# A feature-interaction kernel: where a chunk's last low part is made, and the order of loads in the first chunk

### Which function is being tuned?

```python
e = jnp.stack([tbl_0[ids[:, 0]], ..., tbl_38[ids[:, 38]]], axis=1)   # 512 x 39 x 16
for idx, (W, b) in enumerate(params):                                # three layers, 128 outputs
    z = relu(jnp.einsum('bhd,bkd,hks->bsd', x0, xk, W) + b[None, :, None])
    if idx != n_layers - 1:
        xk = z[:, :64, :]; direct.append(z[:, 64:, :])
    else:
        direct.append(z)
logit = jnp.sum(jnp.concatenate(direct, axis=1), axis=-1)
h = jnp.concatenate([logit, dense_ctx], axis=1)
h = relu(h @ W_top1 + b_top1); h = relu(h @ W_top2 + b_top2); y = h @ W_top3
```

### What does the change do?

The low part of the last group of a body is made by VectorE inside the next body, behind that body's first (double) product; the last body still makes its own at its end. In the first chunk the fixed rows are loaded ahead of the replicated tiles, both kinds shared between two queues; the last two parts (tiles 14 to 19) are issued only when the part with tiles 7 to 9 has landed; and the products of layer 1 are made one group at a time. VectorE's work on the weights of layers 1 and 2 starts only when chunk 0 is gathered.

```diff
--- before.py
+++ after.py
@@ -128,6 +128,7 @@
 GATHERS = {1: 1, 6: 9}
 assert sum(GATHERS.values()) == GB
 LOW_LAG = 1
+LATE = (LOW_DVE, STACKED, ALONE)
 
 
 COUNTED = {
@@ -287,9 +288,9 @@
                 engine.dma_start(dst, src.unsqueeze(1).broadcast_to([n, COPIES, entries * D])) \
                     .then_inc(x0_written, 16)
 
-        def load_same(engine, c):
-
-            for p, n, row in ANCHORS:
+        def load_same(engine, c, runs=ANCHORS):
+
+            for p, n, row in runs:
                 src = x0_rows[bass.ds(c, 1), row:row + 1, 0:N]
                 src = bass.AP(src.tensor, src.offset, [[N, n], [1, N]])
                 engine.dma_start(x0_same[p:p + n, :], src).then_inc(same_loaded, 16)
@@ -343,6 +344,7 @@
 
         block = ctx.enter_context(nc.Block())
         WRITES = 2
+        HELD = 5
 
         @block.sync
         def _(sp):
@@ -351,9 +353,13 @@
             sp.dma_start(w0b_sb, w0b).then_inc(w0_loaded, 16)
             write_x0(sp, 0)
             sp.wait_ge(x0_written, 16 * WRITES)
-            for part, loaded in zip(FIRST_PARTS, first_loaded):
+            load_same(sp, 0, ANCHORS[0::2])
+            load_replicated(sp, 0, 0, FIRST_PARTS[0], first_loaded[0])
+            for q in range(1, len(FIRST_PARTS)):
+                if q == HELD:
+                    sp.wait_ge(first_loaded[q - 2], 32)
                 for e in range(2):
-                    load_replicated(sp, 0, e, part, loaded)
+                    load_replicated(sp, 0, e, FIRST_PARTS[q], first_loaded[q])
             sp.wait_ge(x0_written, 16 * WRITES * 2)
             sp.wait_ge(x0_ready, 1)
             load_same(sp, 1)
@@ -422,11 +428,14 @@
 
         @block.vector
         def _(dve):
+            def paired(c, index):
+                return index in PAIRED and not (isinstance(c, int) and c == 0)
+
             def multiply(c, index):
 
 
                 layer, t, n, (p, *_), _ = BODY[index]
-                pair = index in PAIRED
+                pair = paired(c, index)
                 slots = product(index, p, n)
                 if pair:
                     n += BODY[index + 1][2]
@@ -455,6 +464,7 @@
                                         axis=AX.X, op=ALU.add).then_inc(logit2_ready, 1)
 
             def make_low(c, index):
+                index %= len(BODY)
                 if index in STACKS:
                     dve.wait_ge(stack_rounded, count("stacked", c, index))
                     at = STACKS.index(index)
@@ -469,7 +479,11 @@
                     dve.wait_ge(first_loaded[q], 32)
 
             def body(c, indices):
+
                 late = []
+                if not (isinstance(c, int) and c < 1):
+                    late = [(c - 1, i - len(BODY)) for i in range(len(BODY) - LOW_LAG, len(BODY))
+                            if BODY[i][4] in LATE]
                 for index in indices:
                     layer, t, n, _, kind = BODY[index]
                     if layer == 1:
@@ -490,26 +504,27 @@
                                 dve.wait_ge(rep_loaded[q], 32 * (c + 1))
                     if index == STARTS[2]:
                         while late:
-                            make_low(c, late.pop(0))
+                            make_low(*late.pop(0))
                         dve.wait_ge(xk1_ready, c + 1)
                     if kind == LOW_DVE:
                         while late:
-                            make_low(c, late.pop(0))
-                    if index - 1 not in PAIRED:
+                            make_low(*late.pop(0))
+                    if not paired(c, index - 1):
                         wait_slot(dve, c, index)
-                        if index in PAIRED:
+                        if paired(c, index):
                             wait_slot(dve, c, index + 1)
                         multiply(c, index)
-                    if kind in (LOW_DVE, STACKED, ALONE):
-                        late.append(index)
-                    while late and late[0] <= index - LOW_LAG:
-                        make_low(c, late.pop(0))
+                    if kind in LATE:
+                        late.append((c, index))
+                    while late and late[0][1] <= index - LOW_LAG:
+                        make_low(*late.pop(0))
                     if index == 8 and not (isinstance(c, int) and c == 0):
                         logits2(c - 1)
                     if index == N1 + N0 + 3:
                         logits01(c)
-                for index in late:
-                    make_low(c, index)
+                if isinstance(c, int) and c in (-1, C - 1):
+                    while late:
+                        make_low(*late.pop(0))
 
             everything = range(len(BODY))
 
@@ -520,6 +535,7 @@
             for n_taken, index in enumerate(WEIGHT_ORDER):
                 layer, t, n, (p, *_), kind = BODY[index]
                 if index == 0:
+                    dve.wait_ge(gather_done[0], 16 * GB)
                     dve.wait_ge(w1_loaded, 16)
                 if index == N1 + N0:
                     dve.wait_ge(w2_loaded, 16)
@@ -732,7 +748,8 @@
                                          w_sb[layer][0:p, t:t + n, :], ACT.Copy).then_inc(w_rounded, 1)
             act.wait_ge(biases_loaded, 16 * 7)
             act.wait_ge(x0_written, 16 * WRITES)
-            load_same(act, 0)
+            load_same(act, 0, ANCHORS[1::2])
+            load_replicated(act, 0, 1, FIRST_PARTS[0], first_loaded[0])
             copy_same(0)
             for index in LAYER0:
                 if index in SPLIT + STACKS:
```

### Where does the old version spend its time?

How to read it: one execution, slowest core, us unless ns; L and a number is a source line. 1 busy time by engine, 2 the same in 40 slices (tenths; PEclk the granted TensorE clock), 3 DMA queues, 4 the chain that set the end, 5 groups by cost and what they waited for, 6 DMA issues and landing times.

```text
span 665.1 us, 7215 instructions
## 1 busy us (share of the span) xinstructions
PE 608.6 (92%) x1916; PEld 358.2 (54%) x1916; DVE 571.7 (86%) x507; ACT 303.2 (46%) x374; POOL 462.2 (69%) x293
## 2 busy tenths in 40 slices
PE   0077999999999999999999999999999999999998
PEld 0034555556565655555665655556565656555554
DVE  3175899999999999999999999999999999999660
ACT  3023555435444645445445545444354545454223
POOL 6516768686877878686878878686869878726250
PEclk9987999999999999999999999999999999999999
DMA  6799797876949395867859394958859493942000
GB/s 223 164 202 202 151 205 144 185 153 145 204 97 216 78 223 104 200 137 164 185 117 219 83 220 88 211 116 181 169 137 211 88 222 75 221 95 67 1 0 0
DMA packets 28431, 98.13 MB, mean 148 GB/s; under 512 B 8033, under 2 KB 16993, under 8 KB 20354
## 3 DMA queue, kind: packets, MB, share of 16 engines
q1 hardware_dynamic: 21252, 93.54, 64.0%
q0 software_dynamic: 5120, 1.32, 2.0%
q10 hardware_dynamic: 2046, 3.13, 1.4%
HBM read 94.14 MB, written 3.84 MB: 147 GB/s over the span
## 4 chain that ended last, share of the span: by engine, by line
PE 55%; DVE 15%; POOL 14%; issue 6%; ACT 5%; DMA 4%; DVEq 1%; SPq 0%; ACTq 0%; POOLq 0%
PE z L569 25%; DVE products L442 13%; POOL low L341 10%; PE z L580 9%; PE z L575 7%; PE z L577 7%; POOL gathered L391 4%; ACT high L673 3%; PE z L559 2%; DMA x_same<-x_rows 1%; PE d_products L633 1%; DVE d_products L442 1%; PE z L563 1%; PE z L562 1%; ACT xk L657 1%
## 5 line engine op out<-in xcount | busy, mean ns | idle before, releaser
L341 POOL TENSOR_TENSOR low<-products,high 128x1024 fp32r<-128x1024 f32 x128 | 303.4, 2389 | 138.3 <-ACT high L673 137.8
L442 DVE TENSOR_TENSOR products<-x_rep,xk 128x1024 f32<-128x1024 f32 (+1 forms) x256 | 331.4, 1346 | 17.2 <-ACT xk L657 16.7
L569 PE MATMUL z<-products,w_whole 128*128 128x512 f32 x640 | 301.1, 601 | 37.9 <-DVE products L442 37.9
L673 ACT ACTIVATE high<-products 128x1024 fp32r<-128x1024 f32 x128 | 135.2, 1058 | 187.6 <-DVE products L442 170.9
L569 PEld LDWEIGHTS z<-products,w_whole 128*128 128x128 f32 x640 | 121.9, 191 | 143.8 <-issue 127.8
L391 POOL DMA_INDIRECT gathered<-in_tables,rows_sb x160 | 158.1, 988 | 44.5 <-issue 42.1
L575 PE MATMUL z<-high,w_high 128*128 128x512 f32 x352 | 184.7, 525 | 2.5 <-ACT high L673 2.5
L577 PE MATMUL z<-high,w_low 128*128 128x512 f32 x352 | 139.0, 395 | 0.0
L580 PE MATMUL z<-low,w_high 128*128 128x512 f32 x352 | 114.3, 406 | 13.1 <-POOL low L341 11.3
L575 PEld LDWEIGHTS z<-high,w_high 128*128 128x128 f32 x352 | 67.0, 190 | 40.8 <-issue 24.7
L577 PEld LDWEIGHTS z<-high,w_low 128*128 128x128 f32 x352 | 66.9, 190 | 37.7 <-issue 27.1
(11 more groups left out here) (41 smaller groups left out, 154.8 us busy)
## 6 DMA issues: line engine op xcount, KB each, us to landing
x_rep<-x_rows SPq DMA_DIRECT2D x60, 768.0 KB, 15.0
x_rep<-x_rows SPq DMA_DIRECT2D x62, 512.0 KB, 8.0
x_rows<-gathered SPq DMA_DIRECT2D x15, 225.0 KB
x_rep<-x_rows SPq DMA_DIRECT2D x8, 384.0 KB, 13.8
x_rep<-in_w ACTq DMA_DIRECT2D x2, 1280.0 KB, 9.7
gathered<-in_tables,rows_sb POOLq DMA_INDIRECT x160
x_same<-x_rows SPq DMA_DIRECT2D x15, 78.0 KB
x_rep<-x_rows SPq DMA_DIRECT2D x4, 256.0 KB, 4.9
```

Of the source, the lines that this page charges most:

```text
L341: ops.tensor_tensor(low[0:p, slot, 0:n, :], product(index, p, n), high[0:p, slot, 0:n, :].bitcast(fp32), ALU.subtract).then_inc(low_by[kin ...
L442: nc.vector.tensor_tensor(slots, rep, row.unsqueeze(1).broadcast_to([p, n, N]), ALU.mult).then_inc(made, 1 + pair)
L569: mm = nc.tensor.matmul(out, w_whole[0:p, at, i, :], product(index, p, n)[:, i, :], start=(first and i == 0), stop=(last and i == n - 1))
L673: nc.scalar.activation(high[0:p, slot, 0:n, :], product(index, p, n), ACT.Copy).then_inc(rounded, 1)
```

### What were the times without the change?

| what | value |
|---|---|
| time, median of 3 runs | 665.04 us (664.86 to 666.28) |
| the profiled execution | 666.94 us, span 665.1 us |
| TensorE matmuls busy | 608.6 us, 92% |
| VectorE busy | 571.7 us, 86% |
| ScalarE busy | 303.2 us, 46% |
| GpSimd busy | 462.2 us, 69% |
| DMA, mean | 148 GB/s |
| from the first double product of one chunk to that of the next | 272.76 to 309.81 us |

### What was predicted before the run?

The prediction took TensorE to set the pace in repeated chunks, but not alone: GpSimd's low parts came late. From 665.0 us it subtracted 11 us (boundaries) and 5.6 us (opening), giving 648.5 us, 641 to 657 us in 8 cases of 10.

### Did it help?

Change in run time: -3.5%.

The changed kernel takes 642.38 us (641.76 to 643.21) against 665.6 us for the kernel before on the same chip: a ratio of 0.9652, 95% interval 0.9635 to 0.9669, so 23.2 us less. Its profiled execution has a span of 641.4 us against 665.1.

The account below looks back on a forecast made before the run.

Parts of the forecast that it names:

- Where the time acts, and by what chain: Layer 1 at chunk boundaries: TensorE waits for GpSimd's first low parts, a wait beginning on VectorE, idle 0.70 us for ScalarE.
- The size of that wait, 11 us: TensorE in layer 1: 10 of 11.3 us idle time go, plus about 1 us of smaller delays.
- The 2.33 us of the stack's low part at the end of a chunk: VectorE at a chunk's end: the low part takes 0.69 us elsewhere, 2.33 us here because the loop's turn falls into it.
- The shift of the chain by 1.4 us: VectorE at the chunk boundary: with the low part behind the double product, the chain starts 0.70 + 0.69 = 1.4 us sooner.
- The opening, 5.6 us: First chunks: earlier fixed rows, a single first product in layer 1 and less blocking in chunk 1 save 5.6 us together.
- the 2.5 us counted for the first chunk's layer 0: Fixed rows issued ahead of replicated tiles land some 6 us sooner; as the second group needs tiles 4 to 6, 2.5 us.
- The single first product in layer 1: Opening chunk, layer 1: making one product first takes 1.1 us off the 3.79 us wait at 45.62.
- chunk 1's fixed rows: They block ScalarE 6.56 us and TensorE pays 2.45 us, then 1.26 us of GpSimd; some 2 us should go.
- The way to the other side: Deferred low part reaches TensorE too late and held tiles stop the opening 2 us or more: about 667 us; slower: 0.04.
- the supposed turn: VectorE at a chunk's end: the loop's turn, said to make the deferred low part ready only about 2.3 + 0.7 us later.

### Why was the prediction nearly right in its sum and wrong in its parts?

The main cause: at each of 15 boundaries between chunks, TensorE waited in layer 1 for low parts (the rests of products that were rounded) that GpSimd made late, because VectorE started the chunk's first double product late: it first made the low part of the old chunk's last stacked group (the stack), and was held in it by GpSimd for 1.64 us. Moving the last stack's low part behind that product starts it 3.15 us earlier in relation to TensorE, and TensorE's step per chunk falls from 37.42 to 35.89 us. With that move alone the kernel took 643.19 us against 665.37; together with the new opening it took 642.38 us.

**Where the time acts, and by what chain: right.** The prediction named the wait of TensorE for the first low parts of layer 1, and followed it back through ScalarE's rounding to VectorE's order of work. The idle time put down to GpSimd's low parts fell from 11.3 to 1.3 us. With VectorE's order left as it was and half of GpSimd's last low part in each chunk left out, the double product could start 1.08 us sooner, and TensorE gained 1.06 us per boundary (649.64 us in all), which shows the link by itself.

**The size of that wait, 11 us: mis-sized, it measured 23.0 us.** The step took the matmuls' idle column for TensorE's loss and added 1 us for the rest. The column shows 0.66 us at a boundary; counted from start to start of the same matmuls the low parts of groups 1, 3 and 5 come 0.95, 0.40 and 0.20 us late, together 1.55 us, and two of them carry no wait on the matmul's row. Matmul rows carry modelled ends which overlap the next start (0.40 us long, 0.23 us apart), so a short delay disappears under them. The Trainium skill says this in "Perfetto Trace Analysis", section "Tensor Engine Instruction (MATMUL, LD_WEIGHTS)": the end time is estimated from the instruction, not observed. This case's trace agrees, with 23.0 us lost by starts against 11.3 us by the idle column. The rows of the weight loads did show the three waits (1.09, 0.58 and 0.36 us, each 0.14 to 0.18 us more than the loss); the page before put 30.4 us down to them and the page after 2.2 us.

**The 2.33 us of the stack's low part at the end of a chunk, taken for 0.69 us of work plus the loop's turn: wrong.** It was a hold by GpSimd. In the kernel before, at the boundary that the prediction read:

```profile
306.86 2.37 POOL L341 TENSOR_TENSOR low<-products,high 128x1024 fp32r<-128x1024 f32 x1 [0.81 <-ACT high L673]
```

GpSimd's low part runs to 309.23 us, and VectorE's, started at 307.45 beside it, ends at 309.78. The very last stack low part of the kernel, behind which no loop turns, takes 2.51 us as well and ends 0.55 us after a GpSimd low part (648.30 against 647.75). With a wait for GpSimd put ahead of it the instruction takes 0.69 us (the kernel takes 671.53 us, as nothing starts sooner by that); with GpSimd's instruction cut by 1.08 us it is shorter by 1.08 us, and the kernel takes 649.6 us. VectorE's stack low part is the one product-side operation here with both inputs in SBUF, the working memory: the products read xk or x0_bank from PSUM, the memory in which the matmuls' results stand, and VectorE's other low parts read d_products from PSUM. The products run beside the same GpSimd instructions at an unchanged 1.21 us. The two other stack low parts of a chunk take 0.69 us; they fall beside none of GpSimd's low parts (one meets the last 0.02 us of one), and beside its gathers they are not longer. The Trainium skill states the rule in "SBUF — State Buffer", section "Who interferes with whom": a VectorE instruction with two SBUF inputs contends with a GpSimd instruction that reads SBUF, for a pair of ports that is an exclusive lock, and the order of issue decides who blocks. The traces agree with it: VectorE, which starts 0.4 to 0.6 us after GpSimd, ends 0.55 us after GpSimd whether GpSimd's instruction takes 2.37 us or 1.29 us. That ports are what is shared is the Trainium skill's statement; the runs show the hold.

**The shift of the chain by 1.4 us, once the low part stands behind the double product: too small, it is 3.15 us.** To 0.70 us of waiting for ScalarE and 0.69 us of work comes the hold, 1.64 us, and about 0.1 us between instructions. After the move GpSimd's instruction has nearly ended when the low part begins, and it takes 0.81 us. Since TensorE had only about 1.55 us to win per boundary, this error cost the sum nothing, which is luck and not insight: half of the shift is spare, and TensorE rather than the chain now sets the pace.

**The opening, 5.6 us: mis-sized, it is between 2.5 us won and 0.4 us lost.** With the new opening alone the kernel took 665.61 us against 665.37, ratio 0.9985 (0.9963 to 1.0006). Of its three terms the 2.5 us counted for the first chunk's layer 0 failed. The head start was real: the first product of layer 0 starts at 26.48 us instead of 32.42. But the layer is done 0.8 us later, by what follows, read from two traces and not tried one by one. VectorE, the changed kernel:

```profile
32.25 0.68 DVE L451 TENSOR_TENSOR products<-x_rep,x_bank 64x512 f32<-64x512 f32 x1 [4.55 <-DMA x_rep<-x_rows]
```

The second group needs tiles 4 to 6, and they land at 32.25 us, so TensorE starts early and then stands still twice. TensorE, the changed kernel:

```profile
34.44 0.50 PE L578 MATMUL z<-stacks,w_stack_high 128*128 128x512 f32 x1 [2.83 <-DVE stacks L471]
...
36.63 0.80 PE L591 MATMUL z<-high,w_high 128*128 128x512 f32 x1 [1.46 <-ACT high L689]
...
39.36 3.27 PE L585 MATMUL z<-products,w_whole 128*128 128x512 f32 x4
```

After these gaps the granted clock falls; stretch, length, busy times of the engines, granted clock, DMA share and GB/s in the changed kernel:

```profile
37.00:40.00 3.00, 3.00 (x7) 2.12 (x7) 0.91 (x1) 0.00 (x0) 0.00 (x0) 0.50 0.96 213
```

The clock is 0.50 of full speed, the 1.2 GHz level, and the matmuls of the split group start 0.43 us apart. The same layer in the kernel before:

```profile
33.79 3.75 PE L569 MATMUL z<-products,w_whole 128*128 128x512 f32 x4 [33.79 <-DVE products L442]
...
39.96 1.88 PE L569 MATMUL z<-products,w_whole 128*128 128x512 f32 x4
```

In both kernels the first four matmuls of the layer are slow (3.75 us). But in the kernel before TensorE works on without such gaps, and from 39.03 us its matmuls of the split group start 0.23 us apart. So the last four matmuls of layer 0 take 3.27 us instead of 1.88, and layer 1's first state is begun at 42.66 us instead of 41.87. The single first product in layer 1 gave the 1.1 us that the prediction counted (a wait of 2.66 us instead of 3.79) and wins that back: TensorE starts layer 1 at 45.28 us, 0.3 us sooner than before. For chunk 1's fixed rows some 2 us were counted, and they are copied 1.3 us sooner (51.87 against 53.21 us): the write ahead of their loads is issued 2.0 us later (39.78 against 37.77 us), and the loads follow 8.3 us after it instead of 11.4. TensorE's wait there falls from 2.45 to 1.09 us.

**The way to the other side, that the deferred low part comes too late for TensorE: did not occur.** The low part ends at 333.21 us, 1.66 us before the matmul that reads it (334.87); before it was 1.66 us as well. The prediction had it ready later because of the supposed turn.

So the sum of 648.5 us (its terms as written, 665.0 - 11 - 5.6, make 648.4) came within 6.1 us of the 642.4 measured partly by luck: a boundary term 12 us too small stood beside an opening term at least 3 us too large, and 1.7 us were given back in the last dense layers.

### What carries over to other kernels?

Measure a matmul engine's loss from start to start of the same instructions in a period, not from its idle column: short waits hide under modelled ends, and here half of the loss was there. Look at the rows of the weight loads too, which printed the waits that the matmuls' rows left out. When an instruction takes three times its usual duration in one place, look at what the other engines run at that moment and when theirs ends, before calling it overhead. And when a row of engines hands work on, the first product of the next unit should not stand behind a chore of the last one whose result is not yet wanted.

### What did the runs show of the hardware?

A busy row may hold standing still: the 48 stack low parts are 59.3 us of VectorE's busy time in the kernel before and 32.9 us where a wait for GpSimd stands ahead of the last of each chunk, so 26.4 of 571.7 busy us were spent standing behind GpSimd's instructions, whose results these low parts do not use, and no idle time was recorded.

The last dense layers cost more in the faster kernels. The time from the last stack matmul to the end is 1.7 us longer in the changed kernel, and it lies here. TensorE, kernel before and kernel after, the same 16 matmuls:

```profile
653.98 7.13 PE L633 MATMUL d_products<-products,x_rep 128*128 128x512 f32 x16
```

```profile
628.56 8.83 PE L649 MATMUL d_products<-products,x_rep 128*128 128x512 f32 x16
```

A gap of 0.69 us stands shortly ahead of them in both. In the three kernels that ran faster (642, 643 and 650 us) the longest of these matmuls takes 1,057 to 1,061 ns, in the three slower ones 697 ns, and over the 16 matmuls the granted clock is 0.81 in each of the three faster ones (the changed kernel, the deferral alone, GpSimd's low part halved), against 1.00 in the three slower ones. In the faster ones some of them start 0.85 us apart, at the 1.2 GHz level, and the rest 0.43 us apart. What decides between the two was not tried.
